# Weight-form differences of a fast matrix product made by GpSimd instead of VectorE

## What was changed

The function w_differences moves from VectorE's program to GpSimd's, with the same four subtractions. On VectorE it stood in each quad after the fifth addition; on GpSimd it stands at the head of the quad, ahead of the quad's four products, behind a wait for w_forms of the same key. TensorE waits for GpSimd's semaphore.

```diff
@@ TensorE
             if c == 0:
-                t.wait_ge(v_raw, RAW[kind, p, 1] + 1)
+                t.wait_ge(p_raw, RAW[kind, p, 1] + 1)
@@ VectorE
-        def w_differences(key):
-            kind, p, k = key
-            wf = wform[kind].rearrange("p (f c j) -> p f c j", f=7, c=8)
-            cs4 = slice(4 * k, 4 * k + 4)
-            v.drain()
-            v.tensor_sub(wf[:, 3, cs4, :], wf[:, 5, cs4, :], wf[:, 0, cs4, :])
-            v.drain()
-            v.tensor_sub(wf[:, 4, cs4, :], wf[:, 2, cs4, :], wf[:, 3, cs4, :])
-            v.tensor_sub(wf[:, 5, cs4, :], wf[:, 2, cs4, :], wf[:, 5, cs4, :])
-            v.drain()
-            v.tensor_sub(wf[:, 6, cs4, :], wf[:, 1, cs4, :], wf[:, 4, cs4, :]).then_inc(v_raw)
...
             if m == 8:
                 w_forms(("g", 0, 0))
-                w_differences(("g", 0, 0))
             if m == 9:
                 w_forms(("g", 0, 1))
-                w_differences(("g", 0, 1))
...
             v.tensor_add(out(2), x4[3], u7t).then_inc(v_comb)
             if last_up is not None and kind == "g":
                 peak(last_up, 3)
-            if key:
-                w_differences(key)
@@ GpSimd
+        def w_differences(key):
+
+            kind, p, k = key
+            wf = wform[kind].rearrange("p (f c j) -> p f c j", f=7, c=8)
+            cs4 = slice(4 * k, 4 * k + 4)
+            g.wait_ge(v_rfree, RAW[key] + 1)
+            g.tensor_sub(wf[:, 3, cs4, :], wf[:, 5, cs4, :], wf[:, 0, cs4, :])
+            g.drain()
+            g.tensor_sub(wf[:, 4, cs4, :], wf[:, 2, cs4, :], wf[:, 3, cs4, :])
+            g.tensor_sub(wf[:, 5, cs4, :], wf[:, 2, cs4, :], wf[:, 5, cs4, :])
+            g.drain()
+            g.tensor_sub(wf[:, 6, cs4, :], wf[:, 1, cs4, :], wf[:, 4, cs4, :]).then_inc(p_raw)
+
+        w_differences(("g", 0, 0))
+        w_differences(("g", 0, 1))
         g.wait_ge(s_sxb, 1)
         for n in range(NQUAD):
             p, c, kind = n // 4, n % 2, "gu"[n % 4 // 2]
+            if kind == "g":
+                w_differences(("u", p, c))
+            elif p + 1 < NPAIR:
+                w_differences(("g", p + 1, c))
             for j, (k, made) in enumerate(TILES):
                 th = (0, 1, 1, 0)[k]
                 g.wait_ge(v_comb, 7 * n + made)
```

More of the change, by code:

```diff
@@ L285, in build_nc @@
     d_a12, d_a22b, v_s4 = [S("d_a12%d" % c) for c in range(2)], [S("d_a22b%d" % c) for c in range(2)], S("v_s4")
-    d_raw, s_raw, v_rfree, v_raw = [S("d_raw0"), S("d_raw1")], S("s_raw"), S("v_rfree"), S("v_raw")
+    d_raw, s_raw, v_rfree, p_raw = [S("d_raw0"), S("d_raw1")], S("s_raw"), S("v_rfree"), S("p_raw")
     d_wdr, s_wdr, v_wdo, d_wdo = S("d_wdr"), S("s_wdr"), S("v_wdo"), S("d_wdo")
```

## What the kernel has to compute

```python
def _quant_weight(w):
    scale = jnp.mean(jnp.abs(w)) + EPS
    return jnp.clip(jnp.round(w / scale), -1.0, 1.0), scale
def _quant_act(x):
    s = jnp.max(jnp.abs(x), axis=-1, keepdims=True) / 127.0 + EPS
    return jnp.clip(jnp.round(x / s), -128.0, 127.0), s
def _qlinear(x, w):
    wq, ws = _quant_weight(w)
    xq, xs = _quant_act(x)
    return jnp.einsum('bsi,oi->bso', xq, wq) * xs * ws
...
xn = _layernorm(x, axis=-1)          # x: (8, 2048, 2048)
gate = silu(_qlinear(xn, w_gate))    # 2048 -> 8192
up = _qlinear(xn, w_up)              # 2048 -> 8192
x = x + attention(xn, wq, wk, wv, wo) + _qlinear(gate * up, w_down)
```

## The kernel as it stood

| | |
|---|---|
| three timed runs, us | 4838.29, 5168.03, 5005.02 (median 5005.02) |
| profiled execution, us | 4850.23 |
| its span, slowest core (cores 4803.2 to 4848.3), us | 4848.3 |
| granted TensorE clock per core, mean | 0.942 to 0.946 |
| TensorE busy over the span | 4103.9 us, 85% |
| VectorE busy | 2721.7 us, 56% |
| ScalarE busy | 2460.6 us, 51% |
| GpSimd busy | 1135.6 us, 23% |
| window 2500 to 3900 us: TensorE, VectorE, ScalarE, GpSimd busy, us | 1320.69, 1191.14, 999.40, 594.81 |
| granted clock in that window | 1.00 |

### One profiled run, no edit

How to read it: one execution, slowest core, us unless ns; L and a number is a source line. 1 busy time by engine, 2 the same in 40 slices (tenths; PEclk the granted TensorE clock), 3 DMA queues, 4 the chain that set the end, 5 groups by cost and what they waited for, 6 DMA issues and landing times.

```text
span 4848.3 us, 66727 instructions; the slowest of 8 cores (4803.2 to 4848.3 us)
## 1 busy us (share of the span) xinstructions
PE 4103.9 (85%) x21410; PEld 1687.1 (35%) x21410; DVE 2721.7 (56%) x3906; ACT 2460.6 (51%) x2826; POOL 1135.6 (23%) x990
## 2 busy tenths in 40 slices
PE   2767777777777778699999999999999979999999
PEld 1322222222222222243444444444444434444444
DVE  1444455544555566224888888888888874322200
ACT  1345566565656677302777777777777742111100
POOL 1322121111111111001444444444444411000000
PEclk6888898988988899899999999999999999999999
DMA  9134444444444445876666656556665586665433
GB/s 148 52 120 127 128 145 145 129 138 134 140 130 133 135 133 135 223 199 179 171 169 178 171 170 177 171 170 177 172 171 175 163 255 219 184 203 192 145 111 109
DMA packets 339283, 766.76 MB, mean 158 GB/s; under 512 B 61056, under 2 KB 126848, under 8 KB 320512
## 3 DMA queue, kind: packets, MB, share of 16 engines
q1 hardware_dynamic: 274272, 640.84, 45.6%
q0 software_dynamic: 30880, 54.53, 5.3%
q10 hardware_dynamic: 33792, 67.11, 4.0%
HBM read 649.13 MB, written 134.22 MB: 162 GB/s over the span
## 4 chain that ended last, share of the span: by engine, by line
PE 51%; DMA 15%; DVE 10%; issue 9%; ACT 6%; DVEq 5%; POOL 2%; SPq 1%; ACTq 1%; POOLq 0%
PE pair L599 14%; PE pair L626 11%; PE pair L385 7%; PE pair L539 5%; DMA arena<-wuP 4%; DMA arena<-wdT 4%; PE pL L599 3%; DMA arena<-wgP 3%; ACT arena L1047 2%; PE pL L626 2%; PE pO L626 2%; DVEq L921 2%; DMA arena<-wdq_s 2%; DVE arena L832 2%; POOL arena L1420 2%
## 5 line engine op out<-in xcount | busy, mean ns | idle before, releaser
L599 PE MATMUL pair<-arena 128*128 128x512 f16 x5632 | 1254.1, 379 | 77.7 <-DVE arena L835 63.6
L599 PEld LDWEIGHTS pair<-arena 128*128 128x128 f16 x5632 | 542.7, 98 | 768.3 <-issue 134.9
L626 PE MATMUL pair<-arena 128*128 128x512 fp8e4 x3072 | 750.1, 380 | 34.3 <-DMA arena<-wdq_s 31.5
L701 DVE TENSOR_REDUCE mx<-pair 128x2 f32<-128x1024 f32 x384 | 465.6, 1223 | 411.1 <-PE pair L410 406.2
L1047 ACT ACTIVATE arena<-pair 128x1024 bf16<-128x1024 f32 x544 | 543.1, 1012 | 44.4 <-PE pair L442 42.9
L1059 ACT ACTIVATE arena<-arena 128x1024 f32<-128x1024 f32 x384 | 404.5, 1053 | 309.8 <-DMA arena<-wgP 115.7
L1416 POOL TENSOR_TENSOR arena<-arena 128x512 f32<-128x512 f32 x256 | 370.6, 1463 | 793.3 <-DVE arena L943 639.7
L1420 POOL TENSOR_TENSOR arena<-arena 128x512 f32<-128x512 f32 x256 | 334.3, 1321 | 516.3 <-DVE arena L943 382.2
L626 PEld LDWEIGHTS pair<-arena 128*128 128x128 bf16 x3072 | 300.1, 98 | 402.1 <-issue 44.9
L385 PE MATMUL pair<-arena 128*128 128x512 bf16 x1536 | 387.1, 414 | 35.3 <-DMA arena<-wv 17.9
L1371 POOL TENSOR_TENSOR arena<-arena 128x512 f32<-128x512 f32 x80 | 102.1, 1276 | 1331.3 <-ACT arena L1036 1210.5
(11 more groups left out here) (135 smaller groups left out, 5670.4 us busy)
## 6 DMA issues: line engine op xcount, KB each, us to landing
arena<-wdT SPq DMA_DIRECT2D x256, 512.0 KB, 4.5
arena<-wgP SPq DMA_DIRECT2D x128, 512.0 KB, 4.4
arena<-wuP SPq DMA_DIRECT2D x128, 512.0 KB, 4.3
arena<-wgP SPq DMA_DIRECT2D x64, 1024.0 KB, 6.0
arena<-wuP SPq DMA_DIRECT2D x64, 1024.0 KB, 6.4
h_s<-arena SPq DMA_DIRECT2D x256, 256.0 KB, 4.4
arena<-h_s ACTq DMA_DIRECT2D x64, 1024.0 KB, 12.8
arena<-wdq_s SPq DMA_DIRECT2D x256, 256.0 KB, 3.4
```

The source lines that it names most:

```text
L599: ins = t.matmul(x4[bk], wform[kind][:, wf * 1024 + dc * 128:wf * 1024 + (dc + 1) * 128], form[af][:, dc * 1024 + c * 512:dc * 1024 + c * ...
L626: ins = t.matmul(x4[k], hq[gi % 2][:, ic * 512 + k * 128:ic * 512 + (k + 1) * 128], wds[j % 4][:, (ic % 4) * 512:(ic % 4 + 1) * 512], star ...
L701: v.tensor_reduce(mx4[:, :, s % 4, s // 4], both(key).rearrange("p (e t) -> p e t", e=2), AXX, ALU.max).then_inc(read(key))
```

## Expected

A mixed loop through rounding, GpSimd products, ScalarE's clip and VectorE's peaks was taken to bound the kernel. 32 pairs times (2 x 3.8 - 1.2) = 205 us on 4850 gave 5055; predicted 5060 us, range 4970 to 5220.

## Timing with the edit

New time over old: 1.043, so slower.

The changed kernel took 5034.49, 5061.56, 5350.23 and 5350.51 us (median 5205.9), the kernel before beside it 4838.29, 4844.73, 5005.02 and 5168.03 us (median 4924.88). Some executions of either kernel ran longer with one die at a lower granted clock; the ratio leaves them out, and where the profiled execution of an experiment was such a one, its rows are read from core 0, on the other die. The ratio is **1.043**, 95% interval 1.030 to 1.055: slower. The profiled execution took 5034.49 us against 4850.23 us, 184 us more.

The account below looks back on a forecast made before the run.

Parts of the forecast that it names:

- Main cause: On GpSimd, differences ahead of the quad's products (5.5 us for four) delay ScalarE's down_clip, then VectorE's w_down and peaks.
- Term 1: Up turns: second product ends 8.2 us after rounding instead of 4.4, so each grows about 3.8 us, 14.2 to 18.0.
- Term 2: The two gate turns of a pair, having no such peaks, can win back about 1.2 us of waits together.
- hardly moves: TensorE's wait for the differences stays nearly the same: the last would end about 5.5 us after rounding, as L835 did.
- rival that GpSimd would be twice as fast in f16: GpSimd's f16 differences at 0.66 us, 2.7 us in all: loop grows 1.0 us, about 4875 us; within 2% got 0.15.

## Review

### Why the prediction was right, and where its sum was not

A turn below is the time from one quad's second addition on VectorE to that of the next; a pair is four quads, gate 0, gate 1, up 0 and up 1, and the two up turns are those that start in up 0 and in up 1.

**Main cause, right.** The prediction said that GpSimd's differences would delay the products that ScalarE and VectorE wait for. They stand ahead of them, and in up quads that delay lies on a loop that closes once a quad: forms rounded, product 2, absolute value, down clip, down rounding, peaks, the first two additions of the next quad, forms rounded. With the differences on GpSimd in the up quads alone the kernel was 3.75% slower (interval 3.4 to 4.1), the whole change 4.3% (3.0 to 5.5); in the gate quads alone it was 0.67% slower (0.26 to 1.07). With all differences on GpSimd the two up turns grew from 13.55 and 14.25 us to 16.13 and 16.58 us on average. That is 4.9 us a pair, times 32 about 157 of the 187 us that the quads lost: this delay on the loop in up quads is the main cause of the slower time. Moving ScalarE's down clip ahead of the absolute values, and nothing else, brought the loss down to 2.0% (1.3 to 2.7) and each up turn by 1.2 us, so the loop does run through it as predicted.

**The total, close by luck.** Forecast was 5060 us on a profiled run of 4850 us, or 205 us by the sum, 32 pairs times two up turns of 3.8 us less 1.2 us won back in the gate turns; the profiled run took 184 us more (5034.49 us). The sum came close because two terms erred in opposite ways. The median of the four executions, 5205.9 us, lies inside the range of 4970 to 5220, but it is the middle between 5061.56 and 5350.23 us and says little about the forecast.

**Term 1, each up turn 3.8 us longer: too large.** The means grew by 2.3 us (up 1 to gate 0) and 2.6 us (up 0 to up 1). Two pieces can be read off the timelines. The start of the down rounding, on which the prediction's 3.8 us rested, came 3.37 us later in the turn up 1 to gate 0 (13.04 us after the second addition, 9.67 us before the change) and 3.71 us later in the turn up 0 to up 1 (12.74 and 9.03 us). GpSimd took 3114.86 - 3109.74 = 5.12 us for the four f16 differences with their drains, not 5.5. Then the down rounding itself fell from 1.73 to 0.70 us, which was not in the sum: before the change it began 1.33 us after GpSimd had started two products (3028.24 and 3029.57 us), and in the changed kernel it begins when GpSimd's four products are done (3119.83 and 3120.60 us). 3.37 - 1.03 = 2.34 us, the growth of the turn; in the other turn 3.71 - 1.05 = 2.66 us, again its growth. The Trainium skill, "SBUF — State Buffer", section "SBUF: two separate sides", says that VectorE and GpSimd share one pair of ports under an exclusive lock, which a VectorE operation takes in a 2-port mode or, against a GpSimd operation that reads SBUF, with two inputs in SBUF. The 1.73 and 0.70 us agree with it if the rounding, which has one input, runs in a 2-port mode; no run here shows the mode.

**Term 2, the gate turns give 1.2 us a pair back: wrong in sign.** They cost 0.44 + 0.56 = 1.0 us more. Gate 0 to gate 1 was at 11.46 us and stayed there in 22 of 32 turns: there VectorE waits for TensorE ahead of its second addition (1.04 us), so a relieved VectorE had nothing to give. Gate 1 to up 0 went from a median of 12.62 to 13.39 us, and to 13.41 us in the kernel that has GpSimd make the differences in gate quads alone. TensorE's wait for the weight forms "hardly moves", the prediction said. At this turn it moved, from 0.37 to 1.15 us: the last difference ended 7.70 us after the second addition (3135.57 to 3143.27), and 6.91 us after the same addition before (3045.58 to 3052.49). Over 2450 to 3950 us the wait fell, from 56.1 to 24.1 us, because ahead of gate 0 TensorE now comes so late that the forms are ready. The rounding of the forms lengthened from 1.42 to 2.07 us there, as it now ran beside gate 0's late products. In the changed kernel (L821 is the rounding, L1404 the last difference, L599 the quads' matmuls):

```profile
3136.18 2.07 DVE L821 TENSOR_SCALAR arena<-arena 128x512 f16<-128x512 f32 x4
...
3143.52 13.97 PE L599 MATMUL pair<-arena 128*128 128x512 f16 x64 [1.15 <-POOL arena L1404]
```

**What was not in the prediction at all: the granted clock.** It was 1.00 over the quads before and 0.94 after. A halved clock right behind a stall looks like the loss itself, but mostly isn't. In a turn up 1 to gate 0 of 16.55 us, TensorE stalled 3.38 us, ran at half speed for over 5 us and still waited 1.5 us for VectorE at the end; with up 0's differences moved behind that quad's products, the stall ahead shrank to 2.22 us and the turn stayed at 16.55 us. Most of these turns took 16.5 to 16.6 us, at a mean granted clock of 0.80 (changed kernel) as well as at 1.00 (up 0's differences behind the products). The lower clock cost time only in gate 0 to gate 1, where TensorE sets the pace: 9 of the 32 turns took 13.00 to 13.15 us, at a clock of 0.87, instead of 11.46. The turn behind each of these was about 0.65 us shorter (12.75 us against 13.39), so a hit cost 1.0 us net, some 9 us in all. In the kernel with GpSimd's differences in up quads alone 21 of the 32 turns were hit. What decides which turn is hit stays open.

**The rival that GpSimd would be twice as fast in f16 (0.66 us an operation) fell.** One difference in f16 took 1.15 us where VectorE did not slow it, against 1.27 us for a product in f32.

The sum that holds, a pair, by the means: 2.6 + 2.3 us in the up turns, 0.6 us in gate 1 to up 0 (the later weight forms, less what the turns behind a hit give back), 0.4 us in gate 0 to gate 1 (the clock), 5.9 us; times 32 is 189 us, and 187 were measured from the first second addition to the last.

### What to carry to other kernels

Before work goes to an idle engine, look at what that engine hands on next and who stands behind it in the other engines' programs. GpSimd was 23% busy and VectorE 56% over the span, and moving 350 us of VectorE's work away made the kernel 4% slower, because the product that others stand behind came over 3 us later, once in each up quad, on a loop that already set the pace there. Where the loop passes through an in-order engine, the cheapest cure may be that engine's order: one call moved on ScalarE took back half of the loss. And work put beside another engine's two-input operations is not free even where both have time.

### What the runs showed of the hardware

- VectorE and GpSimd slow one another on some operations. Three peaks (two f32 inputs in SBUF, 128x512) took 2.12 us alone and 4.77 us beside GpSimd's f16 differences, which themselves took 1.42 to 1.61 us there and not 1.15. The rounding to f8 of 128x1024 took 0.69 to 0.70 us alone and 1.73 us beside a product, the four roundings of the forms 1.42 and 2.07 us. VectorE's additions with one input in PSUM kept their 0.68 to 0.69 us beside GpSimd.
- GpSimd's f16 differences, 128x512, took 1.15 us at best, 2.8 times VectorE's 0.41 us. The Trainium skill, "GPSIMD Engine Reference", section "Engine selection", puts GpSimd at about 2x slower for two inputs; the f32 operations here agree (1.27 us a product on GpSimd, 0.68 us a peak on VectorE, 1.9 times). In f16 the gap was wider, as VectorE's difference took 0.41 us and GpSimd's 1.15 us; these are different operations, so the effect of the type alone is not measured.
- TensorE's granted clock was 0.50 over the 5.6 us behind a wait of 3.38 us, 0.54 over the first eight matmuls behind one of 3.37 us, and 0.57 over the four us behind one of 2.72 us; behind waits of 1.39 and 1.51 us it stayed at 1.00, and so it did behind one of 2.22 us in the kernel with the first up quad's differences behind its products. 0.50 is the lower of its two levels, 1.2 of 2.4 GHz. Stretches of the changed kernel, granted clock third from the end, behind a stall of 2.72, of 3.38 and of 1.51 us:

```profile
2718.00:2722.00 4.00, 3.88 (x11) 1.44 (x12) 2.72 (x7) 3.75 (x3) 2.40 (x3) 0.57 0.47 126
3108.40:3114.00 5.60, 5.60 (x14) 1.97 (x15) 3.77 (x8) 1.06 (x1) 3.98 (x4) 0.50 0.78 197
3125.00:3131.00 6.00, 6.00 (x29) 2.70 (x30) 5.49 (x11) 3.39 (x3) 4.44 (x4) 1.00 0.61 204
```
